# Three PSUM banks for the sampled pairs of a deformable convolution, with the offsets' convolution in a bank of the distances

## The edit

The offsets' convolution writes bank 0, the first bank of the distances' pair, instead of bank 2. It waits until ACT has evicted the distances of the band before it (dist_ready) instead of until the offsets of the band before have been evicted. The convolution of the samples moves to bank 2, the turned windows to banks 3 and 4, and the sampled pairs use banks 5, 6 and 7: pair p of a band takes bank p % 3. PE then waits for the DVE eviction of the pair that used the bank last: p - 3, or, for the first three pairs of a band, pair 9, 10 or 8 of the band before. The work and the order of the steps on each engine stay.

```diff
--- before.py
+++ after.py
@@ -359,7 +359,7 @@
         B_T, B_A, B_B, B_G, B_AB, B_O, B_ST, B_W = range(8)
 
 
-        B_OFF, B_CONV, B_ZT, B_S = 2, 3, (4, 5), (6, 7)
+        B_OFF, B_CONV, B_ZT, B_S = 0, 2, (3, 4), (5, 6, 7)
 
 
         def zT_copied(n, g):
@@ -368,6 +368,10 @@
             v = g + 1 - a
             na = (TGROUPS + 1) // 2
             return n * na + a, n * (TGROUPS - na) + v
+
+        def pair_before(n, p):
+
+            return PAIRS * n + p - 3 if p > 2 else PAIRS * (n - 1) + (9, 10, 8)[p]
 
         def sampled_pair(b):
 
@@ -723,13 +727,13 @@
                 mm.then_inc(located, 1)
 
             def sample(n, u, p):
-                b = (PAIRS * u + p) % 2
+                b = p % 3
                 if p == 0:
                     wait(pe, weights_ready, TAPS * (n + 1))
                     a, v = zT_copied(n, TGROUPS - 1)
                     pe.wait_ge(zT_a, a)
                     pe.wait_ge(zT_v, v)
-                wait(pe, lows_ready, PAIRS * n + p - 1)
+                wait(pe, lows_ready, pair_before(n, p) + 1)
                 for w in (2 * p, 2 * p + 1):
                     cols = min(WC, WW - w * WC)
                     at = (w % 2) * BR * WC
@@ -786,7 +790,7 @@
 
             def offsets(n, u, _):
                 wait(pe, z_lo_ready, n + 1)
-                wait(pe, off_evicted, n)
+                wait(pe, dist_ready, n)
                 convolve_offset_parts().then_inc(off_done, 1)
 
             def prologue():
```

## The program it belongs to

```python
def _L1_conv_ref(x, w_off, b_off, w_def):          # the second stage, 3 x 3, K2 = 9 taps
    x = jax.nn.relu(x)
    offset = conv(x, w_off, padding=1) + b_off      # 18 channels: 9 taps, (y, x)
    py = base_y + off[:, :, 0]
    px = base_x + off[:, :, 1]
    samp = _bilinear_gather(x, py, px)              # 0 outside of the image
    return jnp.einsum('bckhw,ock->bohw', samp, w_def)

x = x + _L0_conv_ref(_gn(x), Wa, ba, Wb, bb, Wg, bg, Wo, bo)
x = x + _L1_conv_ref(_gn(x), w_off, b_off, w_def)
```

## The kernel as it stood

| | |
|---|---|
| median of 3 executions | 1829.31 us (1827.27 to 1837.66) |
| profiled execution, its own time | 1831.98 us |
| span of the profile | 1830.2 us |
| PE (matmul) busy | 1640.2 us, 90% |
| PEld (weight load) busy | 1168.8 us, 64% |
| DVE busy | 1010.1 us, 55% |
| ACT busy | 978.9 us, 53% |
| POOL busy | 912.7 us, 50% |
| PE in the stretch 900 to 1357 us | busy 424.51 of 457.00 us, granted clock 0.99 |

### Its profile

How to read it: one execution, slowest core, us unless ns; L and a number is a source line. 1 busy time by engine, 2 the same in 40 slices (tenths; PEclk the granted TensorE clock), 3 DMA queues, 4 the chain that set the end, 5 groups by cost and what they waited for, 6 DMA issues and landing times.

```text
span 1830.2 us, 28521 instructions
## 1 busy us (share of the span) xinstructions
PE 1640.2 (90%) x10451; PEld 1168.8 (64%) x10452; DVE 1010.1 (55%) x1780; ACT 978.9 (53%) x1474; POOL 912.7 (50%) x734
## 2 busy tenths in 40 slices
PE   5999999538999999999999989999999999999997
PEld 4787877326666666666666656666666666666665
DVE  5888888514555555555554544444555555545553
ACT  2555555325555555555555555555555555665542
POOL 2555556135544555555555555455555565554442
PEclk9999999769999999999999999999999999999999
DMA  4344333245555655665666655666666666566551
GB/s 130 104 119 119 115 115 96 85 180 199 204 201 205 204 204 204 215 211 197 218 209 203 211 206 203 212 211 211 211 206 205 213 218 213 208 211 206 208 208 68
DMA packets 146136, 337.07 MB, mean 184 GB/s; under 512 B 10698, under 2 KB 77797, under 8 KB 146021
## 3 DMA queue, kind: packets, MB, share of 16 engines
q1 hardware_dynamic: 131620, 309.58, 50.3%
q10 hardware_dynamic: 14400, 25.96, 4.0%
HBM read 273.54 MB, written 61.95 MB: 183 GB/s over the span
## 4 chain that ended last, share of the span: by engine, by line
PE 38%; DVE 17%; ACT 16%; issue 14%; POOL 7%; DMA 6%; SPq 1%; POOLq 0%; ACTq 0%; DVEq 0%
PE bank L736 13%; ACT z L912 8%; PE pair L710 7%; PE pair L781 6%; PE pair L721 6%; DVE samples_lo L1274 5%; PE bank L754 5%; DVE z_lo L1282 4%; POOL x_bo L1483 4%; DMA hx_all<-hat_x 3%; ACT dist L939 3%; ACT z_hi L923 3%; DVE hats L1261 3%; DMA raw<-x_pad 2%; ACT samples_hi L954 2%
## 5 line engine op out<-in xcount | busy, mean ns | idle before, releaser
L1529 POOL TENSOR_TENSOR weights<-hy_all,hx_all 120x512 f32<-120x512 f32 x576 | 735.3, 1305 | 725.5 <-DMA hx_all<-hat_x 691.1
L736 PE MATMUL bank<-weights,zT 120*128 120x216 f32 (+1 forms) x2816 | 631.4, 350 | 107.1 <-DVE samples_lo L1274 89.7
L1274 DVE SCALAR_TENSOR_TENSOR samples_lo<-bank,samples_hi 128x432 f16<-128x432 f32 (+1 forms) x704 | 405.8, 591 | 479.7 <-ACT samples_hi L954 469.7
L736 PEld LDWEIGHTS bank<-weights,zT 120*128 120x128 f32 x2816 | 501.1, 191 | 252.8 <-DVE samples_lo L1274 138.1
L954 ACT ACTIVATE samples_hi<-bank 128x432 f16<-128x432 f32 (+1 forms) x704 | 363.1, 516 | 357.0 <-PE bank L736 343.0
L754 PE MATMUL bank<-ident,z 128*120 128x128 f32 x1408 | 210.4, 280 | 11.1 <-ACT zT L964 3.7
L710 PE MATMUL pair<-samples_hi,w_hi 128*128 128x512 f16 x576 | 219.5, 381 | 0.9 <-DVE y L1309 0.9
L710 PE MATMUL pair<-samples_lo,w_hi 128*128 128x512 f16 x576 | 218.1, 379 | 0.0
L710 PE MATMUL pair<-samples_hi,w_lo 128*128 128x512 f16 x576 | 218.1, 379 | 0.0
L912 ACT ACTIVATE z<-raw,norm_band 128x690 f32<-128x690 f32 (+2 forms) x128 | 204.7, 1602 | 20.9 <-DMA raw<-x_pad 19.2
L754 PEld LDWEIGHTS bank<-ident,z 128*120 128x120 f32 x1408 | 163.8, 138 | 52.2 <-DVE zT L1295 38.6
(11 more groups left out here) (138 smaller groups left out, 1832.3 us busy)
## 6 DMA issues: line engine op xcount, KB each, us to landing
hy_all<-hat_y SPq DMA_DIRECT2D x192, 600.0 KB
hx_all<-hat_x SPq DMA_DIRECT2D x192, 600.0 KB
raw<-x_pad SPq DMA_DIRECT2D x68, 276.0 KB, 15.5
x_pad<-hy_all SPq DMA_DIRECT2D x64, 276.0 KB, 3.7
weights<-in_x SPq DMA_DIRECT2D x64, 256.0 KB, 3.0
out<-y SPq DMA_DIRECT2D x64, 256.0 KB, 15.4
hat_x<-hats ACTq DMA_DIRECT2D x64, 216.0 KB
hat_y<-hats ACTq DMA_DIRECT2D x64, 180.0 KB
```

Source lines behind the costliest of these rows:

```text
L736: mm = nc.tensor.matmul(sampled_pair(b)[:, :, at:at + BR * cols], zT[0:WPIX, u, w, :], weights[0:WPIX, u, :, w * WC * BR:(w * WC + cols) * ...
L1274: nc.vector.scalar_tensor_tensor(out=samples_lo[:, u, :, c0:c1], in0=sampled_pair(b)[:, :, 0:c1 - c0], scalar=PIXEL_SCALE, in1=samples_hi[ ...
L1529: nc.gpsimd.tensor_tensor(weights[0:WPIX, u, tap, :], hy_all[0:WPIX, k, :], hx_all[0:WPIX, k, :], ALU.mult).then_inc(weights_ready, 1)
```

## Forecast, written ahead of the run

The prediction took TensorE to bound the second stage, with waits for low halves' eviction removable. Pair 10's wait gave -38 us, pair 4's 0, the prologue +2: -36 us, so 1793 us, range 1777 to 1816 us.

## Timing with the edit

New time over old: 0.9705, so faster.

The changed kernel takes 1776.42 us (median, 1773.8 to 1780.8) against 1829.7 us for the kernel before (the median of 4 executions): a ratio of 0.9705, 95% interval 0.9673 to 0.9736.

The account below looks back on a forecast made before the run.

Parts of the forecast that it names:

- The bound: Second stage: TensorE busy over 90% of each band; removable are its waits for low halves' eviction, 30.5 us in 42 waits.
- the wait in front of pair 10: Last pair of a band: with three banks it needs only pair 7, wait gained in full, 0.6 us a band, 38 us.
- The idle time beside the row: Before pair 10, in the band read: convolution's last matmul ends at 1000.78, pair starts at 1001.19, 0.41 us later.
- The estimate's other side: Before pair 10: 0.76 us a band if the two waits of a band share the total evenly.
- pair 4's freed wait: Before pair 4: 0.62 us not gained, since the transposes behind wait for DVE's copy of windows; counted as 0.
- The 2 us for the prologue: Bank shared by offsets and distances: only the prologue waits once more, some 2 us lost.
- The rival that was named: Before pair 0 of the next band: POOL's weights, 3.3 us slack, set the pace; time stays 1829 us (within 0.5%: chance 0.11).

## Afterwards

### Why the prediction had the direction and the mechanism right and the size too small

**The bound.** The prediction took TensorE's waits for the eviction of low halves (samples_lo, DVE's reading of a pair's bank), in front of two of the eleven pairs of each band, for what the third bank removes. That held. With the three banks in place but the old rule for the wait, the kernel took 1826.63 us, its ratio to the kernel before, measured beside it, 1.0015 (0.9984 to 1.0046). The new layout of the banks, offsets and distances in one bank included, is worth nothing that can be measured.

**The main cause.** Nearly all of the gain of 53 us is the wait in front of pair 10, the last of a band. With the old rule for that pair alone the changed kernel took 1820.62 us instead of 1776.42 us, a ratio to the kernel before of 0.9972 instead of 0.9705. Between the evictions of pairs 7 and 8 ACT makes the second part of a later band's pixels (z) and their float16 part (z_hi), and DVE the low part (z_lo), so pair 8's low half comes late; with two banks pair 10 waited for it, with three it needs only pair 7, evicted before z_lo.

**The step that failed: the size of this term.** The prediction took 0.6 us a band for pair 10's wait, 38 us in all. Measured from matmul start to matmul start, the tap in front of pair 10 went from 1.47 to 0.73 us and pair 10 itself from 0.65 to 0.55 us: 0.84 us a band, 50 us over the 60 whole bands. The forecast was 17 us short: 12 us of that are this term. Another 11 us lie outside the whole bands, where 2 us of loss were forecast and the trace after is 9 us shorter (3.2 us of them pair 10's wait in the bands of the start, 2.5 us the scatter of executions, 3.3 us open). The other steps of the whole bands take 6 us back, 14 us lost around pair 4 less what others gained.

Two readings made the term small:

1. The idle time beside the row, 0.41 us, counts from the modelled end of the matmul ahead. A pair that need not wait starts 0.21 us after the start of that matmul, before its modelled end; the pair that waited started 0.79 us after it. The delay was the difference, 0.58 us, and 0.10 us more came from pair 10's own step: its first weight load began at 1001.18 us together with its first matmul at 1001.19, while in the kernel after the loads began at 1015.67 us for a matmul at 1015.88.
2. The band that was read is of the cheap kind, in which z_lo runs at its full speed. The chain in front of the pair, in the kernel before in the band that was read:

```profile
999.64 0.97 DVE L1282 SCALAR_TENSOR_TENSOR z_lo<-z,z_hi 128x780 f16<-128x780 f32 x1 [1.83 <-ACT z_hi L923]
...
1000.53 1.11 DVE L1274 SCALAR_TENSOR_TENSOR samples_lo<-bank,samples_hi 128x432 f16<-128x432 f32 x2
```

and in another band of the same trace, with POOL's products:

```profile
1688.00 3.75 POOL L1529 TENSOR_TENSOR weights<-hy_all,hx_all 120x512 f32<-120x512 f32 x3 [3.15 <-DMA hx_all<-hat_x]
...
1690.62 1.96 DVE L1282 SCALAR_TENSOR_TENSOR z_lo<-z,z_hi 128x780 f16<-128x780 f32 x1 [2.08 <-ACT z_hi L923]
...
1692.50 1.11 DVE L1274 SCALAR_TENSOR_TENSOR samples_lo<-bank,samples_hi 128x432 f16<-128x432 f32 x2
...
1693.15 0.81 PE L736 MATMUL bank<-weights,zT 120*128 120x216 f32 x4 [1.36 <-DVE samples_lo L1274]
```

There the third of POOL's products was under way when z_lo began at 1690.62 and ended at 1691.75; z_lo took 1.96 us instead of 0.97 and pair 10 waited 1.36 us instead of 0.41. Over the 60 bands z_lo took between 0.97 and 1.96 us; in 17 of the 20 bands where it took more than 1.3 us, the step in front of pair 10 lasted z_lo's time plus 0.2 to 0.3 us. In two more bands z_lo was fast and the step lasted 2.46 us all the same. The median of the step is 1.29 us, the mean 1.47 us. The estimate's other side, half of all the waits, was nearer. It was put at 0.76 us, but 30.5 us in 42 waits are 0.73 us each; 0.6 us was chosen between the two sides without a further reason. (The prediction's band of 21.7 us was short too: from start to start it takes 22.29 us.)

**Pair 4: nothing gained, as forecast, and something lost.** The prediction held that pair 4's freed wait moves to the transposes behind it, which wait for a copy of windows that hangs on DVE's own chain: the hats (the bilinear factors made of the distances), the maximum of the distances, and the low halves of earlier pairs. With the old rule for pair 4 alone the kernel took 1786.87 us, 10 us more than the changed one, which lies within the intervals (ratios 0.9788 and 0.9705 to the kernel before, 0.006 either way for the first), not the 0.83 us a band (50 us) that the wait measures; the pair and the transposes around it took 3.00 us together against 3.06. In every band of six traces this stretch is the duration of the hats plus 1.87 to 1.88 us, whether PE waits in front of the pair or behind it. But this stretch did not stay as it was: it went from 2.82 us before (1.71 + 1.11) to 3.06 us after (0.88 + 2.18), 0.24 us a band or 14 us lost, which the prediction had not. The hats in that chain went from 942 to 1172 ns, because they now meet one of POOL's products in 57 of 64 bands instead of 27. With POOL's products cut in halves the hats took 880 ns and the stretch around pair 4 2.76 us, so the length of the product under way is what holds DVE. They meet more often because pair 10's wait is gone: with the old rule for that pair alone they met in 32 bands, with the old rule for pair 4 alone in 50. By which steps the shorter band moves the hats onto the products stays open.

**Left out of the sum.** Pair 4's early eviction lets DVE copy the windows of the next transposes sooner, and the last transposes went from 0.80 to 0.67 us, 8 us in all. The 2 us for the prologue did not come: the second offsets' convolution waits 3.56 us for z_lo in both traces, which ends at 366.60 us after the change, later than the eviction of the distances it now also waits for (364.16 us).

**The rival that was named.** POOL's products were named as what could swallow the gain. Their slack ahead of pair 0 fell, in the bands that were read, from 3.3 to 0.9 us, and PE waited for them for 15.8 us in all after the change, against 17.2 us before: not yet a limit. They become one directly behind it: with DVE's maximum of the distances taken over 8 of its 512 columns PE reached the transposes behind pair 4 0.60 us a band earlier and gave 0.29 us back in front of pair 0. The kernel took 1764.7 us, where 0.60 us in each of 60 bands would have given about 1740.

**DVE beside POOL.** After the change the hats take 694 ns alone and about 1230 ns where a product overlaps them; z_lo, with two SBUF inputs, takes from 907 to 2050 ns; and the halved products cut the hats' mean over all bands from 1172 to 880 ns. The Trainium skill, page "SBUF — State Buffer", section "Who interferes with whom", says that VectorE in a two-port mode, or with two SBUF inputs against a GpSimd operation that reads SBUF, shares a port pair with GpSimd as an exclusive lock, and that the one that comes second is held until the other's instruction ends. This trace agrees: the 53 hats that began during a product ended between 0.55 and 0.61 us after the product did, however much of it had been left.

### What to carry to other kernels

Size a wait over all repetitions of the loop and from start to start of the engine's instructions, not from one iteration and the idle time beside its row; the spread of the instruction that ends the wait (here z_lo, 0.97 to 1.96 us) says how far one iteration can be off. Where a wait is freed, follow the engine to its next wait: one for the same late engine takes the gain back (pair 4), and one with nothing behind it keeps it (pair 10). After a gain of a few per cent look at what had slack before, since the next limit may stand close behind: here it took back 0.29 of the next 0.60 us a band. And where two engines hold each other up, a shift in timing alone can lengthen an instruction that nobody touched.

### What the runs showed of the hardware

DVE and POOL hold each other up, one instruction at a time: a DVE instruction that takes 694 ns alone takes about 1230 ns beside a POOL product of 1.3 us, and cutting the products in halves of 775 ns brings its mean over all bands from 1172 to 880 ns at the price of 11% more time on POOL (852.0 against 766.8 us). One that begins during a product ends a fixed time after the product's end: hats 0.55 us (53 cases after the change), z_lo 0.83 us (38 cases). It goes the other way too: in the kernel before, a product that began at 999.74 us, 0.10 us behind z_lo, took 2.00 us itself, while that z_lo took 0.97 us, as it does alone. After the change the products that began during hats or z_lo ended 1.13 us after those did. DVE's maximum of the distances (18x512) is not held: 0.68 us alone and beside a product. A change that leaves the instructions of both engines as they are shifted how often they meet and so cost about 14 us of what it won. Which bank of PSUM is written by the offsets and which by the samples made no difference that can be measured (ratio 1.0015, 0.9984 to 1.0046).
